# Causal attention and six window-attention layers on one core: stacks cleared and filled during preparation, one inverse root for all blocks, V read in place, the deviation between the rotations, the logarithm ahead

### What is the reference?

```python
def attn(x, q_w, k_w, v_w, o_w):                 # L0_attn, x is layer-normed
    q, k, v = (proj(q_w), proj(k_w), proj(v_w))  # 16 heads of 8
    scores = einsum('bhid,bhjd->bhij', q, k) / sqrt(8) + alibi
    attn = softmax(where(causal, scores, -inf), axis=-1)
    return einsum('bhij,bhjd->bhid', attn, v) @ o_w
for i in range(6):                               # L0_ffn, on layer-normed x
    x = attn_layer(shift_tokens(x), Wqkv[i], ...) + x   # l2norm of q, k; rotary; window 32
    x = ffn_layer(shift_tokens(x), ...) + x             # a * gelu(gate) @ W2 + b2
```

### What was edited?

- Preparation: GpSimd clears the stacks and pads V; groups alternate between two buffers; the first of the three parts is written by ScalarE from PSUM; the first two quads' stacks are filled from preparation's SyncE program, in portions of ten transfers behind the stores of groups 4 to 7. The loops over groups are unrolled.
- Norms of preparation and hand-over: statistics of all 32 blocks first, then one chain for the inverse root of all of them, then the scaling group by group.
- Causal attention: the other two quads of the first sequence are filled after the first quad's maximum rows; V is read from where it lies, without the copy `v_cur`; loops over sequences are unrolled.
- Deep layers: ScalarE's `roots` (logarithm and exponential) stands ahead of the copies of the next layer's weights and tables; VectorE's `mlp_deviation` stands between `rotary(na, ja, 0)` and `rotary(na, ja, 1)` instead of ahead of both.

```diff
@@ class TokenNorm
+    def scale(self, dve, t):
         n = self.GROUP
+        dve.wait_ge(self.turned, START + max(t - 1, 0))
         for k in range(n):
-            dve.bn_stats(self.stats[:, k, :], self.x_all[:, t * n + k, :]).then_inc(self.stat_step, 1)
-        dve.wait_ge(self.stat_step, START + 2 * n * t + n)
-        dve.sem_inc(self.gate, 1)
-        for k in range(n):
-            dve.bn_aggr(self.mv[:, k, :], self.stats[:, k, :]).then_inc(self.stat_step, 1)
-        dve.wait_ge(self.stat_step, START + 2 * n * (t + 1))
-        r = self.root
-        inverse_root(dve, r[:, 0, :], r[:, 1, :], r[:, 2, :], r[:, 3, :], self.mv[:, :, 1], 1e-5, ALU.add,
-                     self.root_step, ROOT * t)
-        dve.wait_ge(self.turned, START + t)
-        for k in range(n):
-            dve.tensor_scalar(self.xn[:, k, :], self.x_all[:, t * n + k, :], self.mv[:, k, 0:1],
-                              r[:, 0, k:k + 1], ALU.subtract, ALU.mult).then_inc(self.normed, 1)
+            b = t * n + k
+            dve.tensor_scalar(self.xn[:, t % 2, k, :], self.x_all[:, b, :], self.mv[:, b, 0:1],
+                              self.root[:, 0, b:b + 1], ALU.subtract, ALU.mult).then_inc(self.normed, 1)
...
+def measure(ln, dve, lo, hi):
+    for k in range(lo, hi):
+        dve.bn_stats(ln.stats[:, k, :], ln.x_all[:, k, :]).then_inc(ln.stat_step, 1)
+
+
+def deviations(ln, dve):
+
+    dve.wait_ge(ln.stat_step, START + ln.blocks)
+    for k in range(ln.blocks):
+        dve.bn_aggr(ln.mv[:, k, :], ln.stats[:, k, :]).then_inc(ln.stat_step, 1)
+    dve.wait_ge(ln.stat_step, START + 2 * ln.blocks)
+    r = ln.root
+    inverse_root(dve, r[:, 0, :], r[:, 1, :], r[:, 2, :], r[:, 3, :], ln.mv[:, :, 1], 1e-5, ALU.add, ln.root_step, 0)
+
+
+def fill_stacks(sp, g, parts_d, bias_d, qst, kst, stacked, b, q, lo=0, hi=20):
+
+    HDA = g.a_hd
+    rows = 9 * HDA
+    n = 0
+    for a in range(3):
+        for c in range(3):
+            r = (a * 3 + c) * HDA
+            for st, i, part in ((qst, 0, a), (kst, 1, c)):
+                if lo <= n < hi:
+                    src = parts_d[b, i, part, 32 * q:32 * q + 32, :].rearrange("(h d) n -> d h n", d=HDA)
+                    sp.dma_start(st[r:r + HDA, q, :, :], src).then_inc(stacked[q], 16)
+                n += 1
+    for i, st in enumerate((qst, kst)):
+        if lo <= n < hi:
+            sp.dma_start(st[rows:rows + 12, q, :, :],
+                         bias_d[4 * q:4 * q + 4, i, :, :].rearrange("h r n -> r h n")).then_inc(stacked[q], 16)
+        n += 1
+
+
...
@@ prepare, GpSimd, SyncE, TensorE, ScalarE, VectorE
+            start_all(pool, sems + ln.sems + stack_sems)
+            pool.memset(va[:, :, :, :], 1.0).then_inc(va_pad, 1)
+            pool.memset(kst[:, :, :, :], 1.0).then_inc(k_ones, 1)
+            pool.memset(qst[:, :, :, :], 0.0).then_inc(stacks_clear, 1)
+            pool.wait_ge(k_ones, START + 1)
+            pool.memset(kst[0:MROW, :, :, :], 0.0).then_inc(stacks_clear, 1)
 
...
-            with sp.Fori(0, B) as b:
-                for h in range(PER):
-                    t = b * PER + h
-                    sp.wait_ge(split, START + 8 * (t + 1))
-                    for i in range(2):
-                        sp.dma_start(parts_d[b, i, :, :, h * GT:(h + 1) * GT].rearrange("s p n -> p s n"),
-                                     parts[:, i, :, :]).then_inc(stored, 16)
-            sp.wait_ge(stored, START + 32 * GROUPS)
+            for t in range(GROUPS):
+                b, h = t // PER, t % PER
+                if t >= 2:
+                    sp.wait_ge(stored[t % 2], START + 32 * (t // 2))
+                sp.wait_ge(split, START + 6 * (t + 1))
+                for i in range(2):
+                    sp.dma_start(parts_d[b, i, :, :, h * GT:(h + 1) * GT].rearrange("s p n -> p s n"),
+                                 parts[:, t % 2, i, :, :]).then_inc(stored[t % 2], 16)
+                if t == 4:
+                    sp.wait_ge(stacks_clear, START + 2)
+                if t >= 4:
+                    half = t % 2
+                    fill_stacks(sp, g, parts_d, bias_d, qst, kst, stacked, 0, t // 2 - 2, 10 * half, 10 + 10 * half)
+            for i in range(2):
+                sp.wait_ge(stored[i], START + 16 * GROUPS)
 
...
-                dve.wait_ge(stored, START + 32 * t)
+                if t >= 2:
+                    dve.wait_ge(stored[t % 2], START + 32 * (t // 2))
                 for i in range(2):
-                    dve.wait_ge(qkf_ok, START + 2 * t + i + 1)
-                    at = 8 * t + 4 * i
-                    dve.tensor_copy(parts[:, i, 0, :], qkf[:, i, :]).then_inc(split, 1)
+                    at = 6 * t + 3 * i
+                    q = parts[:, t % 2, i, :, :]
+                    dve.wait_ge(qkf_ok, START + 4 * t + 2 * i + 2)
+                    dve.tensor_tensor(rest[:, i, :], qkf[:, t % 2, i, :], q[:, 0, :], ALU.subtract).then_inc(split, 1)
                     dve.wait_ge(split, START + at + 1)
-                    dve.tensor_tensor(rest[:, i, :], qkf[:, i, :], parts[:, i, 0, :], ALU.subtract).then_inc(split, 1)
+                    dve.tensor_copy(q[:, 1, :], rest[:, i, :]).then_inc(split, 1)
                     dve.wait_ge(split, START + at + 2)
-                    dve.tensor_copy(parts[:, i, 1, :], rest[:, i, :]).then_inc(split, 1)
-                    dve.wait_ge(split, START + at + 3)
-                    dve.tensor_tensor(parts[:, i, 2, :], rest[:, i, :], parts[:, i, 1, :], ALU.subtract).then_inc(split, 1)
-
-            ln.vector(dve, 0)
-            with dve.Fori(0, GROUPS - 1) as t:
-
-                ln.vector(dve, t + 1)
+                    dve.tensor_tensor(q[:, 2, :], rest[:, i, :], q[:, 1, :], ALU.subtract).then_inc(split, 1)
+
+            for b in range(B):
+                dve.wait_ge(x_in[b], START + 16)
+                measure(ln, dve, b * NB, (b + 1) * NB)
+            deviations(ln, dve)
+            ln.scale(dve, 0)
+            for t in range(GROUPS):
+                if t + 1 < GROUPS:
+                    ln.scale(dve, t + 1)
                 split_group(t)
-            split_group(GROUPS - 1)
...
@@ hand_over, VectorE
-            with dve.Fori(0, g.B * PER) as t:
-                ln.vector(dve, t)
+            measure(ln, dve, 0, g.B * g.blocks)
+            deviations(ln, dve)
+            for t in range(GROUPS):
+                ln.scale(dve, t)
 
...
@@ causal_attention
-            pool.memset(kst[:, :, :, :], 1.0).then_inc(k_ones, 1)
-            pool.wait_ge(k_ones, START + 1)
-            pool.memset(kst[0:MROW, :, :, :], 0.0).then_inc(stacks_clear, 1)
...
-            for q in range(QUADS):
-                fill(0, q)
             max_rows(0, 0)
-            with sp.Fori(0, B - 1) as b:
+            for q in range(2, QUADS):
+                fill_stacks(sp, g, parts_d, bias_d, qst, kst, stacked, 0, q)
+            for b in range(B - 1):
                 for q in range(QUADS):
                     max_rows(b if q + 1 < QUADS else b + 1, (q + 1) % QUADS)
-
                     sp.wait_ge(st_done, START + 4 * NP * (b * QUADS + q + 1))
-                    fill(b + 1, q)
+                    fill_stacks(sp, g, parts_d, bias_d, qst, kst, stacked, b + 1, q)
...
-                            mm = pe.matmul(p_pv[32 * h:32 * h + HDA + 1, lo:hi], vc[:, J, 4 * q + h, :],
+                            mm = pe.matmul(p_pv[32 * h:32 * h + HDA + 1, lo:hi], va[:, b * NB + J, 4 * q + h, :],
...
-            dve.memset(qst[:, :, :, :], 0.0)
-            dve.memset(p_pv[:, :], 0.0).then_inc(stacks_clear, 1)
-            def take_v(b):
-                dve.wait_ge(proj_a, START + b)
-                dve.sem_inc(dve_gate, 1)
-                dve.tensor_copy(vc[:, :, :, :], va[:, bass.ds(b * NB, NB), :, :]).then_inc(v_cur, 1)
+            dve.memset(p_pv[:, :], 0.0).then_inc(pv_clear, 1)
...
@@ deep_layers, ScalarE slot
-                if swap is not None and j == 6:
-                    act.wait_ge(w_in, BASE + 16 * LOADS * (swap + 1))
-                    act.wait_ge(proj_k, BASE + 2 * G + 4)
-                    take_qk(swap)
-                    act.wait_ge(rot_k, BASE + 2 * G + 4)
-                    take_rot(swap)
                 if body and j == 0:
                     take_x(n, b, 1)
                 if body and j == 4 and following is not None:
                     take_x(n + 1, following, 0)
                 if ahead:
                     roots(na, ja)
+                if swap is not None and j == 6:
+                    act.wait_ge(w_in, BASE + 16 * LOADS * (swap + 1))
+                    act.wait_ge(proj_k, BASE + 2 * G + 4)
+                    take_qk(swap)
...
+                if swap is not None and j == 6:
+                    act.wait_ge(rot_k, BASE + 2 * G + 4)
+                    take_rot(swap)
...
@@ deep_layers, VectorE slot
-                if feed and k == 1:
-                    mlp_deviation(M)
                 if ahead:
                     if swap is not None and j == 7:
```

(161 more changed lines are left out.)

### What did one profiled run look like?

How to read it: one execution, slowest core, us unless ns; L and a number is a source line. 1 busy time by engine, 2 the same in 40 slices (tenths; PEclk the granted TensorE clock), 3 DMA queues, 4 the chain that set the end, 5 groups by cost and what they waited for, 6 DMA issues and landing times. The chain is left out here.

```text
span 4277.3 us, 154300 instructions
## 1 busy us (share of the span) xinstructions
PE 3796.9 (89%) x66640; PEld 2679.7 (63%) x66640; DVE 3200.2 (75%) x6075; ACT 2633.1 (62%) x4625; POOL 2213.9 (52%) x1128
## 2 busy tenths in 40 slices
PE   4488888649999999999999999999999999999997
PEld 2134333337777677776767767777767777677774
DVE  7466666457888787887878877788877887778874
ACT  2045444436677666767666666667676676667664
POOL 0200000046666666666666666666766667666662
PEclk7599999969999999999999999999999999999998
DMA  2322321013222222221232212321213222122222
GB/s 85 52 36 31 40 34 21 21 50 84 52 56 52 52 74 65 54 52 49 52 84 59 52 49 52 84 58 51 52 49 87 54 54 52 49 53 55 52 52 72
DMA packets 161064, 233.62 MB, mean 55 GB/s; under 512 B 43158, under 2 KB 69396, under 8 KB 158612
## 3 DMA queue, kind: packets, MB, share of 16 engines
q1 hardware_dynamic: 160404, 223.89, 21.6%
HBM read 49.31 MB, written 10.49 MB: 14 GB/s over the span
## 5 line engine op out<-in xcount | busy, mean ns | idle before, releaser
L1580 POOL TENSOR_TENSOR byc<-byc,bys 128x1024 f32<-128x1024 f32 x384 | 913.0, 2378 | 492.1 <-DVE byc L1393 488.7
L1587 POOL TENSOR_TENSOR qkr<-byc,rn 128x1024 f32<-128x1024 f32 x384 | 722.4, 1902 | 316.1 <-DVE rn L648 316.1
L566 DVE TENSOR_REDUCE mx<-p_max 128x1 f32<-128x512 f32 (+3 forms) x768 | 393.8, 553 | 207.1 <-PE p_max L416 165.3
L1022 PEld LDWEIGHTS ptr<-pT,v_win 64*64 64x64 f32 x18432 | 394.5, 135 | 218.0 <-issue 217.4
L1596 POOL TENSOR_TENSOR pr<-pr,rsum 128x1024 f32<-128x1024 f32 x192 | 365.5, 1904 | 301.2 <-DVE rsum L1439 301.2
L1603 POOL TENSOR_TENSOR xs_lo<-h_t,xs_hi 64x512 fp32r<-64x512 f32 x96 | 112.6, 1173 | 773.7 <-ACT xs_hi L1260 769.9
L553 ACT ACTIVATE p_t<-p_exp 128x1024 f32<-128x1024 f32 (+1 forms) x320 | 291.6, 937 | 348.7 <-PE p_exp L442 184.8
L1400 DVE TENSOR_REDUCE ss<-sq 128x16 f32<-128x1024 f32 x384 | 448.7, 1210 | 0.9 <-ACT sq L1171 0.9
L1022 PE MATMUL ptr<-pT,v_win 64*64 64x32 f32 x18432 | 438.0, 221 | 3.2 <-issue 3.0
L1033 PEld LDWEIGHTS psc<-oT,wo_s 128*128 128x128 f32 x3072 | 373.4, 195 | 84.6 <-issue 83.8
L1183 ACT ACTIVATE qT<-ptr 128x512 f32<-128x512 f32 x384 | 209.0, 596 | 333.9 <-PE ptr L962 325.2
(11 more groups left out here) (160 smaller groups left out, 8649.8 us busy)
## 6 DMA issues: line engine op xcount, KB each, us to landing
v_win<-v_s SPq DMA_DIRECT2D x768, 128.0 KB
v_win<-v_s SPq DMA_DIRECT2D x768, 64.0 KB
q_stack<-qk_parts SPq DMA_DIRECT2D x144, 64.0 KB
k_stack<-qk_parts SPq DMA_DIRECT2D x144, 64.0 KB
wqkv_in<-in_L_ffn_Wqkv SPq DMA_DIRECT2D x6, 1536.0 KB
qk_parts<-parts SPq DMA_DIRECT2D x16, 384.0 KB, 2.9
rot_next<-c_rotary SPq DMA_DIRECT2D x6, 1024.0 KB
fs<-h_t SPq DMA_DIRECT2D x48, 128.0 KB, 2.3
```

The source lines that it names most:

```text
L566: dve.tensor_reduce(mx[:, c0 // 512, h, I:I + 1], p_max[:, n % 2, 0:c1 - c0], X, ALU.max)\
L1022: mm = pe.matmul(ptr[64 * s:64 * s + 64, a, pp * P + W * r:pp * P + W * r + W], v, pT[at:at + 64, s, pp, W * r:W * r + W], start=True, sto ...
L1580: pool.tensor_tensor(byc[:, j % 2, part, :], byc[:, j % 2, part, :], bys[:, part, :], ALU.add).then_inc(added, 1)
L1587: pool.tensor_tensor(qkr[:, part, :].rearrange("p (h s d) -> p h s d", s=2, d=HALF), byc[:, j % 2, part, :].rearrange("p (s h d) -> p h s ...
```

### How long did it take before?

| | us |
|---|---|
| median of 3 runs | 4280.57 |
| profiled execution, its own time | 4279.11 |
| span of the profile | 4277.3 |
| TensorE busy | 3796.9 (89% of the span) |
| VectorE busy | 3200.2 (75%) |
| ScalarE busy | 2633.1 (62%) |
| GpSimd busy | 2213.9 (52%) |

### Faster or slower?

Run time went up by 1.1%.

The changed kernel took 4324.73 us (median of 4 runs, 4322.44 to 4331.04) against 4277.88 us for the kernel before beside it: a ratio of 1.0113, 95% interval 1.0095 to 1.013. It is slower by 47 us. The profiled execution has a span of 4320.7 us against 4277.3 us.

A forecast was written before the change was run, and what follows sets the result against it. Three stretches, each bound by something else (start: TensorE's wait for stacks; hand-over: VectorE; deep layers: TensorE): 4280.6 - 57 - 2 - 15 - 12 - 2 = 4192.6 us. Predicted 4193 us, 8 times in 10 between 4162 and 4230 us.

The forecast's parts named there:

- The deviation between the rotations: Deep layers: placing the feed-forward's deviation between the two rotations has little left to win, -2 us.
- the strongest way to the other side: Deep layers: deviation holds second rotation, delays mean-square chain in 48 pieces; 2.7 us each adds 130 us, about 4322 us.
- The start: Preparation and first quad of attention: stacks cleared and two quads filled during preparation; 50 plus 7 us gained, -57 us.
- The part on the maximum rows: First quad of attention: its maximum rows no longer queue behind 80 transfers, 7 us gained.
- The wait for the stacks: Start of attention: 50 us taken from TensorE's 60.5 us wait for the first quad's filled stacks.
- The term put at nothing: End of preparation: not expected earlier, as four portions of ten transfers sit on SyncE's queue between the last stores.
- beside work that doesn't use them: Preparation: the change clears the stacks there, alongside work that does not use the stacks.
- V read in place: Attention: reading V where it lies saves perhaps 2 us.
- The hand-over: Between attention and deep layers, paced by VectorE: one chain of small operations replaces eight, -15 us.
- The logarithm ahead of the weight copies: Deep layers, five weight swaps: about 5 us lost at each, half given back by the logarithm going first, -12 us.

### Why was the prediction wrong?

It forecast 4193 us, faster by 88 us; 4325 us was measured, slower by 47 us. The range did not hold it.

**The main cause of the measured outcome is the deviation's new place between the two rotations, where its second product, 4 elements a partition, starts together with GpSimd's addition and waits for all of it: 2.36 us in place of 0.16 us, in 47 of 48 pieces.** Moved alone in the kernel before, it costs 129 us (1.0303 of the time before). Put back in the changed kernel, it gives 138 us and leaves the kernel at 4187 us, faster than before by 2.1%. With the deviation left in its new place but GpSimd's addition held until it is through, the kernel takes 4190 us: it is the meeting of the two engines that costs, not the order of VectorE's work. TensorE waits for the second rotation behind it: 75.7 us between 1000 and 4200 us, a wait that the trace of before does not have.

Term by term:

- "The deviation between the rotations has little left to win: -2 us." This step failed: it cost 127 to 138 us. It looked at VectorE's order alone and not at what another engine is released to do at that place. Ahead of the rotations GpSimd has nothing but the end of its normalisation to do; behind the first one it has, in 47 of 48 pieces, an addition of 2.4 us. The forecast did name a loss of 2.7 us a piece, 130 us in all and 4322 us, as the strongest way to the other side. The path that it named, the held-up second rotation, is right, and moved alone the deviation costs 129 us, which is 2.7 us a piece. What it did not name is what makes the hold long: with the addition held back the second rotation starts 1.4 us behind the end of the first and almost nothing is lost, with the addition beside it 3.6 us and all of it. That 4322 us came so near to 4325 us is partly luck, since the start brought 22 us less than forecast and the logarithm some 10 us more. The forecast gave any loss a chance of 0.025.
- The start, -57 us. The first exponential starts at 165.7 us in place of 200.5 us, so 35 us came. The part on the maximum rows held: from the first maximum to the first exponential 44.4 us in place of 50.7 us, -6 us against -7 us. The wait for the stacks held too: from the first transfer of attention's SyncE program to the first maximum 3.2 us in place of 51.5 us, -48 us against -50 us. The term put at nothing is preparation's end. It was not expected to come earlier; it came 20 us later (that first transfer starts at 118.1 us in place of 98.3 us). The step that failed is that the clears run "beside work that doesn't use them": VectorE's scalar operations do not use the stacks, but they waited for each of the three memsets of 13.8 us to end, 6.0, 13.7 and 11.7 us, and the first scaled block came out at 52.2 us. With each memset cut in 16, that first transfer starts at 96.9 us and the first maximum at 100.4 us: the kernel takes 4304 us, and 21 us come back. In that run the last store of preparation is issued 13.5 us earlier than before (81.2 against 94.7 us) but takes 14.8 us to land in place of 3.2 us, with 30 fills issued ahead of it; whether these are what holds it was not tested.
- V read in place, -2 us. Not resolved. From the first to the last exponential the kernel before took 622.9 us and the changed one 619.3 us, but the kernel before with the deviation moved, which still copies V, took 613.3 us.
- The hand-over, -15 us. Right: from the last exponential to the first memset of the deep layers 52.2 us before and 36.1 us after, -16 us.
- The logarithm ahead of the weight copies, -12 us. Right in mechanism, and forecast at half its size: with it behind the copies the changed kernel loses 23 us. The loss at a swap had been read as about 5 us and half of it forecast to come back, 2.4 us; slot 6 gives back 3.5 us a swap and slot 7 another 0.8 us, so nearly all of it came.

The trace of before already shows the wait that the deviation's term left out. The group of L644, the first product of the same deviation, on the same 4 elements as L646 behind it, and then one of its slots, VectorE first and then GpSimd:

```profile
L644 DVE TENSOR_TENSOR mroot<-mroot 128x4 f32<-128x4 f32 x48 | 27.9, 582 | 0.6 <-ACT mroot L1252 0.6
```

```profile
1293.86 0.65 DVE L644 TENSOR_TENSOR mroot<-mroot 128x4 f32<-128x4 f32 x1
1294.54 0.16 DVE L646 TENSOR_TENSOR mroot<-mroot 128x4 f32<-128x4 f32 x1
```

```profile
1292.58 1.90 POOL L1596 TENSOR_TENSOR pr<-pr,rsum 128x1024 f32<-128x1024 f32 x1 [0.19 <-DVE rsum L1439]
```

L644 ends at 1294.51 us, 0.02 to 0.03 us behind GpSimd's normalisation. In 44 of the 48 pieces it meets such an instruction and ends behind it (the 48 have a median of 0.65 us); in the other four it takes 0.16 us.

The sum of the traces: 54.4 us gained ahead of the deep layers and 97.8 us lost from there on, where the stretch from the first to the last residual addition shows 99 us (3276 us before, 3375 us after). With the deviation put back it is 3248 us: the moved deviation costs 127 us there, and the rest of the change gives 28 us. Of the 127 us an estimate puts 20 us down to TensorE's lower clock: 13 of the slots with the deviation hold a period at it and last 1.5 us longer than the others.

### What carries over to other kernels?

Before an operation is moved on one engine, look at what the operation ahead of it releases on another. On this pair, VectorE and GpSimd, an operation of 0.16 us took as long as the GpSimd instruction beside it, though not in every pairing (products of two operands ran freely beside a memset), so small VectorE work on the critical path belongs where GpSimd is idle, or GpSimd's work must be made to wait for it, and background clears are best cut small where such work runs beside them. Where one operation's mean in a group stands far over that of its like, as 0.58 against 0.16 us here, the profile of before already shows such a wait.

### What did the runs show of the hardware?

- VectorE's `tensor_scalar` from SBUF to SBUF waits for a whole GpSimd memset (13.7 us for 32 elements), and its float32 to bfloat16 copy is slowed too: 0.84 us on average beside small memsets of 0.9 to 1.2 us (ten copies), 0.43 us without. Its `tensor_tensor` on two SBUF operands ran beside a memset in 0.19 us, but waited for a GpSimd `tensor_tensor`, 2.36 us. The Trainium skill states this rule in SBUF — State Buffer, Who interferes with whom: the pair of ports that the two engines share is an exclusive lock for the instruction, taken by VectorE in its two-port modes, and by two SBUF inputs only against a GpSimd instruction that reads SBUF. The traces agree with that rule in all four cases (13.7 us, 0.84 us, 0.19 us and 2.36 us), though no view names the mode in which an operation ran.
- A wait of 2.2 us in every fourth slot also changed the granted clock. Between the first and last slot TensorE stood at its lower level (1.2 in place of 2.4 GHz) for 133 us in the changed kernel, 160 us with the clears cut small, 181 us with the logarithm behind the copies and 219 us with the deviation moved alone; with the product free, by the deviation put back or by the addition held, the changed kernel stood there for 17 us. In the kernel before, where the product is free too, it was 65 us, and 9 of its 15 periods begin at a swap, in slot 6 or behind slot 7; with the logarithm ahead and the product free at most one such period is left. How much of the time goes to the waits themselves and how much to the clock was not separated by a run; the 20 us above are an estimate.
